# Attention and MoE block: constant operand rows built and copied by GpSimd instead of by DMA

### Which function is being tuned?

```python
def attn(x):                       # x: layernormed
    q, k, v = (einsum('bpm,hmd->bphd', x, W) + b for W, b in (Q, K, V))
    logits = einsum('bqhd,bkhd->bhqk', q, k) / sqrt(64)
    logits = where(causal_upper, -1e5, logits)
    return einsum('bqhd,hdm->bqm', einsum('bhqk,bkhd->bqhd', softmax(logits), v), O_w) + O_b

x = x + attn(layernorm(x))
h = layernorm(x)                   # every expert is computed, gates of the top two are kept
gate = top2(softmax(h @ router_w.T)), divided by the sum of the two
u = einsum('nh,ehd->end', h, up_proj)
x = x + einsum('ne,enh->nh', gate, einsum('end,edh->enh', silu(u[..., :128]) * u[..., 128:], down_proj))
```

### What does the change do?

The scratch buffer for the patterns and the eight pattern DMAs go away. GpSimd makes the patterns right in buffer 0 of `stack`, for both heads at once (two memsets, two `affine_select` and a one-row memset, each over 1024 elements in place of 512), and later copies them from buffer to buffer with two `tensor_copy` of 64 partitions x 1024 elements each (`spare_rows`), once ahead of each of the three subtractions for the low halves of the remaining weights. `rows_in` counts 2 for a buffer instead of 32, and ScalarE sends a row maximum into a buffer only after GpSimd has copied that buffer on. On SyncE's queue the load of the remaining value weights moves from between the copies of steps 0 and 1 to behind those of step 1.

```diff
@@ -127,7 +127,6 @@
 
         MROWS = DH - 1
         BIG = 65504.0
-        stair, hot = (f16(an_at + i * S // 2, QT, P) for i in range(2))
 
 
         xraw = f32(at_at, TILES, P)
@@ -352,7 +351,7 @@
             def row(m):
 
                 if number(m) == 3:
-                    sp.wait_ge(rows_in[3], 32)
+                    sp.wait_ge(rows_in[3], 2)
                 sp.wait_ge(mrow_done, count(m, 1, 1))
                 sp.dma_start(stack[DH:DH + 1, m[1] % 4, QSH, :, :].rearrange("p h (t q) -> p (h t) q", t=QT),
                              mrow[0:8, m[1] % 2, :]).then_inc(shift_in[m[1] % 2], 16)
@@ -368,11 +367,6 @@
                     sp.dma_start(stack[0:DH, r, :, h, :], halves[own, p, :, :]).then_inc(dup_done[p], 16)
                     sp.dma_start(stack[DH:P, r, 1:3, h, :], halves[own, p, 1:4:2, :]).then_inc(dup_done[p], 16)
 
-            def constants(r):
-                for kind, pattern in ((KLO, stair), (QSH, hot)):
-                    sp.dma_start(stack[DH:P, r, kind, :, :], pattern[DH:P].rearrange("p a b -> p (a b)").unsqueeze(1)
-                                 .broadcast_to([DH, 2, S])).then_inc(rows_in[r], 16)
-
             def step(s):
                 m = minus(s, ROW)
                 if live(m):
@@ -383,15 +377,10 @@
             def first_steps(n0, n1, n2, n3, n4, n5):
 
                 copies(n0)
-                sp.wait_ge(const_done, 3)
-                constants(0)
+                copies(n1)
                 load_w(2)
-                copies(n1)
-                constants(1)
                 copies(n2)
-                constants(2)
                 copies(n3)
-                constants(3)
                 copies(n4)
                 copies(n5)
 
@@ -449,16 +438,18 @@
             g.memset(Vh[:, :, :, :, DH:VW], 1.0).then_inc(ident_done, 1)
             pool.wait_ge(ident_done, 6)
 
+            stair, hot = (stack[DH:P, 0, kind, :, :].rearrange("p h (t k) -> p (h t) k", t=QT) for kind in (KLO, QSH))
             for pattern in (stair, hot):
-                g.memset(pattern[DH:P], 0.0).then_inc(ident_done, 1)
+                g.memset(pattern, 0.0).then_inc(ident_done, 1)
             pool.wait_ge(ident_done, 8)
-            g.affine_select(out=stair[DH:P], in_=stair[DH:P], compare_op=ALU.is_ge, fill=-BIG, base=-1,
-                            pattern=[[0, QT], [-1, P]], channel_multiplier=1).then_inc(ident_done, 1)
-            g.affine_select(out=hot[DH:P], in_=hot[DH:P], compare_op=ALU.not_equal, fill=BIG, base=-1,
-                            pattern=[[0, QT], [-1, P]], channel_multiplier=1).then_inc(ident_done, 1)
-            pool.wait_ge(ident_done, 10)
-            g.memset(stair[DH:DH + 1], SC).then_inc(const_done, 1)
-            pool.wait_ge(const_done, 3)
+            g.affine_select(out=stair, in_=stair, compare_op=ALU.is_ge, fill=-BIG, base=-1,
+                            pattern=[[0, 2 * QT], [-1, P]], channel_multiplier=1).then_inc(ident_done, 1)
+            g.affine_select(out=hot, in_=hot, compare_op=ALU.not_equal, fill=BIG, base=-1,
+                            pattern=[[0, 2 * QT], [-1, P]], channel_multiplier=1).then_inc(rows_in[0], 1)
+            pool.wait_ge(ident_done, 9)
+            pool.wait_ge(rows_in[0], 1)
+            g.memset(stack[DH:DH + 1, 0, KLO, :, :], SC).then_inc(rows_in[0], 1)
+            pool.wait_ge(rows_in[0], 2)
             g.memset(minus_half, -0.5).then_inc(half_done, 1)
             pool.wait_ge(half_done, 1)
 
@@ -481,13 +472,25 @@
                 g.tensor_tensor(lo[:, 1:PAIRS, :], wraw[i][:, 1:PAIRS, :], hi[:, 1:PAIRS, :],
                                 ALU.subtract).then_inc(wrl_done, 1)
 
+            def spare_rows(r):
+
+                pool.wait_ge(xn_done, 3)
+                wait(pool, wrl_done, r - 1)
+                pool.wait_ge(rows_in[r - 1], 2)
+                for i, kind in enumerate((KLO, QSH)):
+                    g.tensor_copy(stack[DH:P, r, kind, :, :], stack[DH:P, r - 1, kind, :, :]).then_inc(rows_in[r], 1)
+                pool.wait_ge(rows_in[r], 2)
+
             def first_steps(n0, n1, n2, n3, n4, n5):
 
                 normalise(1)
                 normalise(2)
                 normalise(3)
+                spare_rows(1)
                 weights_low_rest(0)
+                spare_rows(2)
                 weights_low_rest(1)
+                spare_rows(3)
                 weights_low_rest(2)
                 for u in range(3):
                     low(n0, u)
@@ -605,7 +608,9 @@
 
             def row(m):
 
-                act.wait_ge(rows_in[m[1]], 32)
+                act.wait_ge(rows_in[m[1]], 2)
+                if m[1] < 3:
+                    act.wait_ge(rows_in[m[1] + 1], 2)
                 act.wait_ge(mrow_done, m[1] + 1)
                 act.dma_start(stack[DH:DH + 1, m[1], QSH, :, :].rearrange("p h (t q) -> p (h t) q", t=QT),
                               mrow[0:8, m[1] % 2, :]).then_inc(shift_in[m[1] % 2], 16)
@@ -763,7 +768,7 @@
                 a.activation(halves[:, r, (3, 1)[i], :], proj_b[i][:, :], ACT.Identity,
                              bias=bias[:, i:i + 1]).then_inc(hi_done, 1)
 
-            act.wait_ge(const_done, 3)
+            act.wait_ge(const_done, 2)
             pipeline(act, first_steps, step, prepare)
 
             def x2_high(b):
@@ -936,7 +941,7 @@
                 maxima(n3, 2)
                 maxima(n3, 3)
                 maxima(n3, 4)
-                dve.wait_ge(rows_in[3], 32)
+                dve.wait_ge(rows_in[3], 2)
 
             def prepare(c):
 
@@ -1091,7 +1096,7 @@
             def k0(n):
                 return where(n)[0]
 
-            dve.wait_ge(const_done, 3)
+            dve.wait_ge(const_done, 2)
             pipeline(dve, first_steps, step, prepare)
 
             def x2_low(b):
@@ -1361,7 +1366,7 @@
             def scores_t(m, u):
                 idx, r = 5 * m[1] + u, m[1] % 4
                 if 0 <= number(m) < 4 and u == 0:
-                    pe.wait_ge(rows_in[number(m)], 32)
+                    pe.wait_ge(rows_in[number(m)], 2)
                 if u == 0:
                     pe.wait_ge(shift_in[m[1] % 2], halfcount(m, 16, 16))
                 if number(m) == 0 and u < 2:
```

### What does the profiler show before the change?

One profiled execution on the slowest core, in us unless ns is written; L12 is line 12 of the kernel. 1 busy time (PEld: TensorE's weight loads), 2 busy tenths in 40 slices (PEclk: granted clock), 3 DMA queues, 4 the chain that ended last, 5 costly groups with the idle time before them and its releaser, 6 DMA issues. The chain is left out here.

```text
span 377.1 us, 13298 instructions
## 1 busy us (share of the span) xinstructions
PE 356.8 (95%) x4933; PEld 268.7 (71%) x4933; DVE 317.5 (84%) x1200; ACT 304.6 (81%) x612; POOL 273.6 (73%) x263
## 2 busy tenths in 40 slices
PE   6687899999999999999999999999899999999994
PEld 2254577788777788777887778877699976566663
DVE  4879888999989999899999899998997678678567
ACT  3667789999889998899988999989973738978881
POOL 5844778777887778877788777787682138788993
PEclk9989999999999999999999999999999999999999
DMA  6898435557565543455433554346200000010010
GB/s 177 167 178 191 101 86 108 118 123 185 149 155 115 125 88 87 94 113 124 97 87 85 115 123 104 86 87 139 70 2 3 2 3 2 1 30 16 16 30 28
DMA packets 42752, 34.03 MB, mean 90 GB/s; under 512 B 9248, under 2 KB 42176, under 8 KB 42688
## 3 DMA queue, kind: packets, MB, share of 16 engines
q1 hardware_dynamic: 42224, 32.79, 39.1%
q10 hardware_dynamic: 464, 0.40, 0.4%
HBM read 5.85 MB, written 1.05 MB: 18 GB/s over the span
## 5 line engine op out<-in xcount | busy, mean ns | idle before, releaser
L511 POOL TENSOR_TENSOR arena<-arena 128x512 f16<-128x512 f32 x152 | 178.6, 1184 | 55.3 <-ACT arena L715 53.0
L1025 DVE CUSTOM_DVE_ANT_0 arena<-bank,arena 128x128 bf16<-128x128 f32 (+3 forms) x256 | 117.4, 487 | 4.0 <-issue 3.1
L1205 PE MATMUL bank<-arena 128*128 128x128 f16 (+2 forms) x520 | 114.1, 255 | 2.6 <-DVE arena L1164 1.1
L1206 PE MATMUL bank<-arena 128*128 128x128 f16 (+2 forms) x520 | 115.4, 255 | 0.0
L1207 PE MATMUL bank<-arena 128*128 128x128 f16 (+2 forms) x520 | 113.8, 255 | 0.0
L708 ACT ACTIVATE arena<-bank 128x512 f32<-128x512 f32 x160 | 95.3, 597 | 20.1 <-PE bank L1378 18.3
L715 ACT ACTIVATE arena<-arena 128x512 f16<-128x512 f32 x128 | 81.6, 638 | 0.9 <-ACT arena L678 0.8
L1374 PE MATMUL bank<-arena 128*128 128x128 f16 (+3 forms) x256 | 76.1, 299 | 2.2 <-issue 1.6
L1407 PE MATMUL bank<-arena 128*128 128x65 f16 x640 | 64.4, 194 | 0.9 <-issue 0.9
L1391 PE MATMUL bank<-arena 128*128 128x128 f16 (+3 forms) x256 | 60.9, 301 | 4.4 <-DMA arena<-arena 3.2
L1408 PE MATMUL bank<-arena 128*128 128x64 f16 x640 | 64.5, 193 | 0.0
(11 more groups left out here) (112 smaller groups left out, 674.4 us busy)
## 6 DMA issues: line engine op xcount, KB each, us to landing
arena<-arena SPq DMA_DIRECT2D x63, 256.0 KB, 3.6
arena<-arena SPq DMA_DIRECT2D x71, 128.0 KB, 3.7
arena<-in_L_attn_x_dram SPq DMA_DIRECT2D x4, 256.0 KB, 3.0
arena<-in_L_ffn_up_proj_dram SPq DMA_DIRECT2D x2, 512.0 KB, 4.6
out_dram<-arena SPq DMA_DIRECT2D x8, 128.0 KB, 2.1
arena<-in_L_attn_O_w_dram SPq DMA_DIRECT2D x1, 512.0 KB, 5.2
arena<-in_L_ffn_down_proj_dram SPq DMA_DIRECT2D x1, 512.0 KB, 4.8
arena<-arena SPq DMA_DIRECT2D x29, 2.0 KB
```

What stands on the lines that cost most here:

```text
L511: g.tensor_tensor(Pl[:, n[1] % 2, u, :], P32[:, (5 * n[1] + u) % 4, :], Ph[:, n[1] % 2, u, :], ALU.subtract).then_inc(pl_done, 1)
L1025: v.tensor_tensor_reduce(junk[:, idx % 2, first:first + n], sn_b[idx % 2][:, first:first + n], mask[:, S - n:S], -1.0 / SC, 3e38, ALU.add, ...
L1205: pe.matmul(dst, ah, bh, start=first, stop=False)
L1206: pe.matmul(dst, ah, bl, start=False, stop=False)
```

### How long did it take before?

| | |
|---|---|
| time, median of 3 | 378.78 us (378.45 to 378.78) |
| the profiled execution | 379.19 us, span 377.1 us |
| TensorE busy | 356.8 us (95%) |
| VectorE, ScalarE, GpSimd busy | 317.5, 304.6, 273.6 us |
| 60 to 260 us | TensorE busy 199.96 of 200 us |
| first 48 us | TensorE busy 36.36 of 48 us |
| DMA traffic | 34.03 MB, 9.11 MB of it in the first 60 us |

### What happened to the run time?

The kernel needs nearly the same time, 0.32% more.

The changed kernel takes 380.15 us, the median of ten executions (379.43 to 381.56), against 379.12 us of the kernel before beside it. The ratio is 1.0032, with a 95% interval from 1.0017 to 1.0046: slower by 0.3%, where 0.5% faster was forecast. The ten spans fall into two groups: five of 377.4 to 377.9 us at a mean granted clock of 0.998 or 0.999, and five of 378.8 to 379.5 us at 0.990 to 0.997.

What follows compares the result with a forecast made beforehand. TensorE is never idle from 60 to 260 us, so only its ramp waits can shrink: 1.2, 0.8 and 0.7 us, a sum of 2.7, less 1 us for VectorE, net about 1.8 us. Predicted 377.0 us, between 375.3 and 378.4.

Steps and rivals of the forecast that it cites:

- where the change acts: In the ramp ahead of TensorE's never-idle stretch, between 14 and 37 us, where TensorE waits three times for DMA data, 4.8 us in all.
- the six new copies of GpSimd: 1.2 us per copy, 2.4 us a pair, fitting GpSimd's 2.88 us wait for ScalarE; all three pairs stay off the path.
- The DMA waits: TensorE's three ramp waits for DMA data, 4.8 us in all, were to shrink by a sum of 2.7 us.
- The first wait: TensorE's 2.24 us wait for the copies of step 0, to shrink by 1.2 us.
- The second wait: TensorE's 0.98 us wait for the copies of step 1, to vanish nearly (0.8 us).
- The sum: 2.7 us from three ramp waits, 1 us off for waits on VectorE's maxima, clock left out: net about 1.8 us.
- The clock: TensorE's granted clock of 0.50 from 20 to 22 us may rise in part, worth up to 1 us; left out.
- the third wait: TensorE's 1.57 us wait for, as read from "issue", the first row of maxima, to lose 0.7 us.
- The forecast's strongest objection: Late value weights, or copies and subtractions late on GpSimd, hold up the first exponentials' low halves: 379.8 us; slower 0.07.
- The other half of that objection: Copies and subtractions line up late on GpSimd, holding up the first exponentials' low halves; part of the 379.8 us case.

### Why was the prediction wrong?

**Main cause.** The changed kernel is slower because its wider build of the patterns on GpSimd holds up VectorE, and so TensorE, at the start. GpSimd builds the constant patterns at the very start, and the change doubled that build from 512 to 1024 elements, so that it ends at 8.7 instead of 6.4 us. In that time VectorE normalises batch 0 with four `TENSOR_SCALAR` instructions from SBUF to SBUF. Each of them ends just behind a GpSimd instruction, and the four take 2.92 instead of 1.24 us. TensorE's first transposes begin at 8.88 instead of 7.29 us, and step 0 is 1.2 us late. With only the width of the build undone, the ratio to the kernel before went from 1.0032 to 1.0004 (0.9993 to 1.0015); with only the wide build put into the kernel before, it was 1.0060 (1.0042 to 1.0079). The Trainium skill, SBUF — State Buffer, section "SBUF: two separate sides", describes the interface that GpSimd shares with VectorE instructions in a two-port mode as "an exclusive lock, not a bandwidth split", held for a whole instruction by whichever starts first. The trace agrees that the block lasts for a whole instruction: normalisations end at 6.64, 7.69, 8.76 and 8.83 us, 0.08 to 0.16 us behind the ends of GpSimd's instructions (6.56, 7.60 and 8.67 us). The starts in the profile do not show who comes first: the third normalisation started at 7.61 us, 0.12 us ahead of GpSimd's memset, and was held all the same.

**The step that failed first: where the change acts.** The prediction put the whole of it between 14 and 37 us and gave the start no term. It priced the six new copies of GpSimd and found room for them, and did not price the doubled memsets and selections, though the diff has them: 1.84 us for two memsets where there were 0.99 us, 1.09 us for each selection where there were 0.64 us. It also took GpSimd's idle time as the only question. An instruction of GpSimd that delays nothing on GpSimd can still delay VectorE. The time of the copies themselves was forecast well enough, 1.2 us each against 1.01 us measured.

**The DMA waits: right in kind, too large, and for another reason.** Forecast was 2.7 us from three waits, from 1.2, 0.8 and 0.7 us. Measured in the changed kernel were 0.76, 0.04 and 0.13 us, 0.9 us in all. The first wait was to shrink because 256 KB of patterns leave; it shrank by 0.8 us because the 448 KB of value weights moved behind the copies of step 1. With the patterns gone and the old order, TensorE's first row scores start 6.81 us after the copies are issued, and it was 6.76 us before; with the new order it is 6.00 us. The second wait turned into one for VectorE's maxima, which is the kind of loss for which the prediction had taken off 1 us.

**The sum: 1.8 us net forecast, about 0.8 us measured once the build is narrow.** (2.7 us less 1 us is 1.7 us; the prediction wrote 1.8 us.) With the bias instruction taken off VectorE in both, the kernel with a narrow build, GpSimd's copies and the new order took 378.69 us and the one with the DMAs 379.58 us, 0.89 us apart; in the traces 0.79 us at 34 us and 0.78 us at 315 us, and 0.78 us already at the first row scores. By these comparisons the gain is that of the moved weights, and the removal of the eight pattern DMAs, which the prediction took for the main gain, shows next to none.

**Why even that gain did not show: the same hold again.** With only the width of the build undone TensorE was 1.44 us ahead of the changed kernel at 30.3 us, and the kernel took 378.75 us against 378.69 us before. VectorE's 128x2 bias instruction came while GpSimd was in its third weight subtraction (32.08 to 33.96 us) and took 1.11 instead of 0.39 us. That subtraction itself began only when the third pair of copies had ended, at 32.00 us, though ScalarE had its input ready at 31.44 us. So the copies did touch the path, against the prediction, and through VectorE. With the bias instruction moved to ScalarE that wait was gone, and a third one took its place in the tail: a 128x4 instruction of VectorE took 1.07 instead of 0.19 us beside an addition on GpSimd.

**The clock: left out, and it took the other side.** The prediction counted a rise of the clock as a bonus. The profiled execution of before showed 0.50 from 20 to 22 us, which cost it about 0.4 us (the third wait ended at 31.79 us, and at 31.41 us in an execution of the same code up to there at full clock). But 35 of 46 other executions of that kernel ran at a mean of 0.998 or more, so there was little to win in the median. The change seems to have made it worse instead: TensorE stands idle ahead of its first transposes, five of ten executions had clocks of 0.990 to 0.997, and their spans were 1 to 2 us longer. With three more warming matmuls in the idle time, all eleven executions kept 0.997 or more and the ratio was 1.0017 (1.0007 to 1.0027). This interval overlaps that of the changed kernel, so the share of the clock, about half of the loss, is likely and not proved. Nor does a low mean clock always cost time: nine of the twelve executions of the kernel before with the bias instruction on ScalarE ran at 0.992 to 0.995, with a median span of 377.3 us, and the other three had one of 377.4 us.

**The forecast's strongest objection was the wrong one.** It was that value weights that arrive late hold up the first exponentials' low halves. Loading them early again made the kernel slower, 381.41 us against 378.69 us of before (ratio 1.0074, 1.0054 to 1.0093). The other half of that objection, copies and subtractions that line up late on GpSimd, is what the trace shows at 32 us, in size 0.7 us.

What stays open: how much of the 2.25 us of the wide build in the kernel before is delay and how much clock. The trace gives 1.25 us of delay, and the clock was low in all of its executions. In the changed kernel, the traces give about 0.65 us of the loss of 1.0 to 1.2 us. Neither a build moved away from VectorE's normalisations as a whole nor the kernel before with only the weight load moved was tried; the second would show the gain of the order by itself.

### What carries over to other kernels?

Work given to an idle GpSimd has to be checked against VectorE's instructions in the same microseconds, not only against GpSimd's own room: a `TENSOR_SCALAR` of VectorE from SBUF to SBUF, even one of 128x2, can wait for the end of a GpSimd instruction, while VectorE's row maxima, which read PSUM, kept their mean of 486 ns (487 before) beside the new copies. When a change shortens a wait, follow the lead from one wait to the next through the trace: here a lead of 1.45 us over the kernel before lost 0.7 us at one crossing with GpSimd, and the 1.1 us that were won by removing that crossing were spent at another in the tail. And take the clock from many executions before counting a dip in the profiled one as something to win.

### What did the runs show of the hardware?

- Small VectorE instructions are held as large ones are: 128x2 took up to 1.28 us and 128x4 up to 1.07 us, against 0.39 us (the median of the 128x2 instruction in the kernel before; 0.17 us at the least) and 0.19 us. Memsets and selections of GpSimd, which touched only partitions 64 to 127, and a memset of one partition held VectorE's 128x128 `TENSOR_SCALAR` (2.92 instead of 1.24 us for four), as subtractions and additions held the small ones.
- Not every VectorE instruction from SBUF to SBUF is held: a 128x4 `RECIPROCAL` took 0.18 us from 5.70 us, in the middle of GpSimd's selection from 5.47 to 6.56 us.
- VectorE gets in between two GpSimd instructions: the four normalisations were let through one behind the first selection, one behind the second, and the last two behind the memset.
- The order of the starts in the profile decides only in part. VectorE's 128x4 instruction at 314.09 us, ahead of GpSimd's addition at 314.21 us, took 0.19 us; at 313.29 us, behind the addition's start at 313.08 us, it took 1.07 us. But the third normalisation, at 7.61 us as far ahead of a memset at 7.73 us, took 1.15 us and ended at 8.76 us, behind the memset's end at 8.67 us.
- TensorE's granted clock was 0.50 from 10 to 12 us after 2.01 us without work ahead of the first transposes, and stayed at 1.00 in another execution after 1.38 us without work at the same place. The Trainium skill, TensorE: Matmul & The Clock Gate, section "Part 1: The HAM clock gate (the "warmup" mystery)", has 1.2 GHz as the lower level and 2.4 GHz as the full one; a 128x512 matmul of step 0 took 0.63 us in the first of these executions and 0.38 us in the second, as the profile models them.
